# Context copied ahead of moments and picks, q and k copied by ScalarE, rows to be routed normed by ScalarE

### What does this kernel compute?

```python
def ffn(h):                                   # 8 experts, H = 176
    probs = softmax(h @ router_w.T)
    vals, idx = top_k(probs, 2); vals = vals / vals.sum(-1)
    return sum_e combine[:, e] * ((silu(gate_e(h)) * up_e(h)) @ down_e.T)

def attn(x):                                  # blocks of 128 tokens, 8 heads of 64
    q, k, v = split(causal_conv(x, conv_w, taps=3) + conv_b)     # 64 wide each
    s = (q @ wq + bq) / 8 @ (k @ wk + bk).T, causal in the block
    ctx = softmax(s) @ (v @ wv + bv)
    return (ctx @ wo + bo) @ proj_w + proj_b

x = x + 0.5 * ffn(layernorm(x))
x = x + attn(layernorm(x))
x = x + 0.5 * ffn(layernorm(x))
```

### What does the change do?

VectorE's `context` (the copy of the heads' sum out of bank F) moves from behind moments, picks and logits to right behind the residual add, which itself moves ahead of picks and places. The copy of q and k with its bias goes from VectorE to ScalarE, and the norm of the rows to be routed from GpSimd to ScalarE, at the end of ScalarE's turn.

```diff
@@ -775,12 +775,6 @@
                             pool.wait_ge(t["normed"], 4)
                         pool.tensor_scalar(ha[:, q, :], x_tile(b), arstd[:, 0:1], shift[:, 0:1], ALU.mult, ALU.add
                                            ).then_inc(t["normed"], 1)
-                    if there(i - 3) and i < TILES:
-                        b, q = i - 3, (u - 3) % GROUP
-                        pool.wait_ge(t["rstd"], i - FIRST_RSTD + 1)
-                        after(pool, t[f"sent{q}"], 32 * (b // GROUP))
-                        pool.tensor_scalar(hr[:, q, 0:D], x_tile(b), arstd[:, 1:2], shift[:, 1:2], ALU.mult, ALU.add
-                                           ).then_inc(t["routed"], 1)
                     for b in SENDS.get(i, ()):
                         q = b % GROUP
                         pool.wait_ge(t["dest"], b + 1)
@@ -862,6 +856,11 @@
                 def write_mask():
                     a.activation(SS[:, :].rearrange("p (h s) -> p h s", s=P), mask_heads[:, :, :], ACT.Copy
                                  ).then_inc(t["exp"], 1)
+
+                def queries(p):
+                    a.wait_ge(t["conv"], 2 * p + 1)
+                    a.activation(qk[p % 2], B[:, 0:2 * P], ACT.Identity, bias=convb_sb[:, 0:1], scale=1.0
+                                 ).then_inc(t["qk"], 1)
 
                 def turned_pair(p):
                     a.wait_ge(t["xT"], 2 * p + 2)
@@ -880,6 +879,7 @@
                                          scale=arstd[:, q:q + 1]).then_inc(t["normed"], 1)
                         if p == 0:
                             turned_pair(0)
+                            queries(0)
 
                 def turned(i):
                     if i == 0:
@@ -907,6 +907,8 @@
                     if there(i - 1):
                         a.wait_ge(t["vo"], i)
                         a.activation(vo[:, (u - 1) % 2, :], F[:, :], ACT.Copy).then_inc(t["vo_sb"], 1)
+                    if qk_pair(i) is not None:
+                        queries(qk_pair(i))
                     if there(i - POST):
                         b = i - POST
                         a.wait_ge(t["hrT"], b + 1)
@@ -943,10 +945,9 @@
                     if there(i) and there(i + 1):
                         a.wait_ge(t["exp"], 2 * i + 1)
                         write_mask()
-                    if there(i - 3) and i >= TILES:
+                    if there(i - 3):
                         b, q = i - 3, (u - 3) % GROUP
                         a.wait_ge(t["rstd"], i - FIRST_RSTD + 1)
-                        a.wait_ge(t["routed"], b)
                         after(a, t[f"sent{q}"], 32 * (b // GROUP))
                         a.activation(hr[:, q, 0:D], x_tile(b), ACT.Identity, bias=shift[:, 1:2], scale=arstd[:, 1:2]
                                      ).then_inc(t["routed"], 1)
@@ -1493,15 +1494,9 @@
                     sums(2, 1, 0)
                     turned_low(-2)
                     sums(3, 1, 1)
-                    queries(0)
                     root_of(moments[:, 1, :, :], 4, 2)
                     sums(4, 1, 0)
                     evict(-1)
-
-                def queries(p):
-                    v.wait_ge(t["conv"], 2 * p + 1)
-                    v.tensor_tensor(qk[p % 2], B[:, 0:2 * P],
-                                    convb_sb[:, 0:1].to_broadcast([P, 2 * P]), ALU.add).then_inc(t["qk"], 1)
 
                 def root(i):
                     root_of(moments[:, (i - 1) % 2, :, :], i - FIRST_RSTD + 1, 1)
@@ -1520,10 +1515,17 @@
                     v.scalar_tensor_tensor(out=shift[:, :], in0=m[:, :, 0], scalar=-1.0, in1=arstd[:, :],
                                            op0=ALU.mult, op1=ALU.mult).then_inc(t["rstd"], more)
 
+                def context(b):
+                    v.wait_ge(t["mha"], b + 1)
+                    v.tensor_tensor(mhaT[:, :], F[:, 0:P], mha_bias[:, 0:1].to_broadcast([P, P]), ALU.add
+                                    ).then_inc(t["mhaT"], 1)
+
                 def add_context(i):
                     b, u = i - 2, i % GROUP
                     v.wait_ge(t["out"], b + 1)
                     st.did(v.tensor_tensor(x_tile(b), x_tile(b), G[:, 0:D], ALU.add))
+                    if there(i - 1):
+                        context(i - 1)
                     st.wait()
                     v.sem_inc(t["res"], 1)
                     st.did(v.bn_stats(astats[:, 1, :], x_tile(b)))
@@ -1533,8 +1535,6 @@
 
                 def turn(i):
                     u = i % GROUP
-                    if qk_pair(i) is not None:
-                        queries(qk_pair(i))
                     if i > 0 and (there(i + COMBINE - 1) or there(i - 3)):
                         root(i)
                     if there(i):
@@ -1548,20 +1548,18 @@
                         v.tensor_tensor(vst_lo[:, :, :].rearrange("p b n -> p (b n)"), B[:, 2 * P:4 * P],
                                         vst_hi[:, :, :].rearrange("p b n -> p (b n)").bitcast(F32), ALU.subtract
                                         ).then_inc(t["qkv"], 1)
+                    if there(i - 2):
+                        add_context(i)
                     if i in PICKS and i <= TILES:
                         if PICKS[i][1] < 4:
                             compare(*PICKS[i])
                         pick(*PICKS[i])
                     if placed(i, False):
                         place(*placed(i, False))
-                    if there(i - 2):
-                        add_context(i)
                     if there(i - POST):
                         copy_logits(i - POST)
-                    if there(i - 1):
-                        v.wait_ge(t["mha"], i)
-                        v.tensor_tensor(mhaT[:, :], F[:, 0:P], mha_bias[:, 0:1].to_broadcast([P, P]), ALU.add
-                                        ).then_inc(t["mhaT"], 1)
+                    if there(i - 1) and not there(i - 2):
+                        context(i - 1)
                     if there(i + 3):
                         turned_low(i)
                     if there(i + COMBINE):
```

### What did one profiled run look like?

The page is one execution under the profiler, slowest core; times in us unless marked ns, Lnnn a source line. Parts: engine busy times, 40 slices in busy tenths (PEclk is TensorE's granted clock), DMA queues, the critical chain, the costliest instruction groups (busy, mean ns, idle before and its releaser), DMA issues. The chain is left out here.

```text
span 731.6 us, 18879 instructions
## 1 busy us (share of the span) xinstructions
PE 651.2 (89%) x5168; PEld 578.7 (79%) x5169; DVE 523.3 (72%) x1829; ACT 490.6 (67%) x1702; POOL 371.3 (51%) x418
## 2 busy tenths in 40 slices
PE   3999799999998689998998989989778999999764
PEld 3986699999997478887777878777568999999743
DVE  6588566666666577778888787878778777777553
ACT  4776566666665288887878778778545666666543
POOL 4300644444442665666877878573647444444500
PEclk9999899999999899999999999999999999999968
DMA  9940344544442321111222222110335644444199
GB/s 307 317 140 1 105 146 138 152 130 130 131 123 78 95 60 37 42 54 53 74 67 74 67 67 67 37 66 9 97 94 166 169 132 123 125 127 128 59 345 345
DMA packets 60424, 85.50 MB, mean 117 GB/s; under 512 B 10032, under 2 KB 46387, under 8 KB 60340
## 3 DMA queue, kind: packets, MB, share of 16 engines
q1 hardware_dynamic: 47332, 49.73, 22.0%
q0 software_dynamic: 13008, 34.69, 15.0%
HBM read 45.77 MB, written 37.44 MB: 114 GB/s over the span
## 5 line engine op out<-in xcount | busy, mean ns | idle before, releaser
L1811 PE MATMUL CC<-w_hi,turned_parts 128*128 x568 | 173.4, 347 | 1.0 <-DVE turned_parts L1336 1.0
L725 POOL DMA_INDIRECT shared<-h_rows,tok_i x71 | 70.1, 987 | 115.4 <-DVE tok_i L1243 42.1
L1811 PEld LDWEIGHTS CC<-w_hi,turned_parts 128*128 128x128 f32 x568 | 104.0, 190 | 1.6 <-issue 1.5
L742 POOL DMA_INDIRECT y_rows<-shared,y_dest x71 | 70.0, 986 | 68.8 <-DVE y_dest L1349 53.2
L818 ACT ACTIVATE shared<-CC 128x176 f32<-128x176 f32 x142 | 45.2, 319 | 74.2 <-PE CC L1811 74.2
L1811 PE MATMUL CC<-w_lo,turned_parts 128*128 x284 | 92.2, 325 | 0.0
L934 ACT ACTIVATE pr<-SS,nmax 128x128 f32<-128x128 f32 x256 | 90.5, 402 | 0.0
L1330 DVE TENSOR_TENSOR shared<-shared,CC 128x176 f32<-128x176 f32 x142 | 47.8, 337 | 47.6 <-ACT shared L818 45.2
L758 POOL TENSOR_TENSOR pr<-pr,prec 128x1024 f32<-128x1024 f32 x31 | 59.0, 1902 | 45.2 <-DVE prec L1572 44.6
L766 POOL DMA_INDIRECT yg<-y_rows,slot_i x64 | 62.5, 977 | 34.4 <-DMA y_rows<-shared 15.5
L789 POOL DMA_INDIRECT h_regions<-h_store,dest x64 | 64.5, 1008 | 29.7 <-issue 17.5
(11 more groups left out here) (376 smaller groups left out, 2070.6 us busy)
## 6 DMA issues: line engine op xcount, KB each, us to landing
yg<-h_regions SPq DMA_DIRECT2D x71, 129.0 KB
y_rows<-shared SPq DMA_DIRECT2D x71, 128.0 KB, 1.7
w_lo<-y_rows SPq DMA_DIRECT2D x9, 512.0 KB, 8.1
x_sb<-in_x_dram SPq DMA_DIRECT2D x8, 512.0 KB, 7.8
out_dram<-x_sb SPq DMA_DIRECT2D x16, 256.0 KB, 5.9
w_hi<-y_rows SPq DMA_DIRECT2D x7, 512.0 KB, 11.5
w_lo<-in_gupT_dram SPq DMA_DIRECT2D x2, 1408.0 KB, 12.5
shared<-tile_oh SPq DMA_DIRECT2D x32, 64.0 KB
```

What stands on the lines that cost most here:

```text
L725: pool.indirect_dma_start(out=rows[:, s % RING, 0:D], out_offset=None, in_=h_dram[:, :], in_offset=bass.IndirectOffsetOnAxis(ap=tok_i[:, s ...
L742: pool.indirect_dma_start(out=y_dram[0:TOPK * TOKENS, :], out_offset=bass.IndirectOffsetOnAxis(ap=y_dest[:, s:s + 1], axis=0), in_=y_sb[:, ...
L1811: i = pe.matmul(CC[:, 512 * (u % 2):512 * (u % 2) + GU], rows_part[:, u % 2, c * P:(c + 1) * P], weights, start=(n == 1), stop=(n == 3 * DC))
```

### What were the times without the change?

| | |
|---|---|
| time, median of 3 runs | 738.89 us (738.21 to 740.78) |
| profiled execution | 733.36 us, span 731.6 us, mean granted clock 0.973 |
| busy over the span | PE 651.2 us (89%), DVE 523.3 (72%), ACT 490.6 (67%), POOL 371.3 (51%) |
| 324 to 500 us (176 us, attention) | PE 160.89, DVE 143.49, ACT 139.16, POOL 131.62 busy, granted clock 1.00 |
| 500 to 580 us | PE 67.62, DVE 62.08, ACT 47.90, POOL 43.07 busy, granted clock 0.96 |
| 330 to 530 us, ACT idle before L902 (for moments) | 16.0 us, 18 times |
| 330 to 530 us, ACT idle before L925 (for transposes) | 24.0 us, 23 times |
| mean of one: L782 on POOL, L915 on ACT (128x256) | 553 ns, 376 ns |
| one L1503 on DVE, one L1447 on DVE | 0.42 us, 0.64 us |
| softmax norm on POOL, L758 | 1904 ns |

### What was predicted before the run?

Mostly VectorE was taken to close the turn. Some 1.8 us lost per four turns, half absorbed, left 0.9 us, 7 us for 32 at most, 5 us likeliest: 743.5 us, range 732 to 751.

### Did it help?

Slower: a run takes 3.4% more time than it did.

The changed kernel takes 763.42 us (760.8 to 764.83, 10 runs) against 738.03 us (735.14 to 742.04, 10 runs) for the kernel before: a ratio of 1.034, 95% interval 1.0316 to 1.0364. It is 25 us slower.

A forecast was written before the change was run, and what follows sets the result against it.

The forecast's parts named there:

- Turns that place, said to lose 1.0 us: On VectorE, ranks and places come behind the projection wait, so the low part of the rows starts 1.0 us later.
- Plain turns, said to lose 0.4 us: On VectorE without picks, the cost is the wait between residual add and heads' product, 0.4 us; two turns of four.
- The turn that picks, said to lose 0.4 us and win back 0.35: One turn in four: about 0.4 us lost on VectorE, 0.35 us won back by the copy of q and k.
- Half of the loss said to be absorbed, since TensorE comes earlier: Of some 1.8 us per four turns, 0.9 us remains, since TensorE arrives earlier and its own limit is near.
- ScalarE's waits, said to hold its new work: Waits for moments (16.0 us) and transposes (24.0 us) hold 0.4 us a turn, plus 0.4 us every second turn.

### Why the prediction had the direction and missed the size

Turn n is here the time between VectorE's reciprocals of tiles n-1 and n (the reciprocal is its last step of a softmax); one turn in four picks experts, the next one places them. The root is VectorE's first work of a turn, the scale of the layer norms; the low part of the rows is what the q and k convolution reads of them.

- **The main cause.** Moving VectorE's residual add and context copy ahead of the rest makes the kernel slower: that order alone, with everything else as before, takes 761.3 us against 737.5, and the whole change 763.4 against 738.0. VectorE's list decides the turn, and the new order adds idle time to it: 0.61 us for the heads' product ahead of the context copy in each turn (12.3 us in 20 waits between 330 and 530 us), and in turns that pick or place also 0.44 us for the projection ahead of the residual add, which the other turns had before. Picks, places and moments, which filled these waits, come behind them and push back the low part of the rows, the gathered rows and the reciprocal. With picks and places put back ahead of the residual add the changed kernel takes 738.6 us, with the context copy also put back 730.8.
- **Turns that place, said to lose 1.0 us.** Right: 7.99 to 8.91 us in turn 22, where the clock stays up.
- **Plain turns, said to lose 0.4 us.** Right: 7.92 to 8.38 us in turn 16. But the prediction counted two plain turns in four, and one of them is the turn behind a place, which loses 1.4 us (7.96 to 9.39 in turn 19).
- **The turn that picks, said to lose 0.4 us and win back 0.35.** The net came out (9.95 to 9.92 us in turn 17), the two terms did not: the new order of VectorE alone left that turn at 9.90 us, and the moves to ScalarE on top of it won nothing.
- **The turn behind a place, not foreseen.** The prediction let the late places delay VectorE only. GpSimd's send of the first placed tile waits for them too, ahead of the softmax norm in its list. The last step of the places starts 7.0 to 8.5 us behind the reciprocal in place of 4.6 to 5.2, so the norm starts 1.56 us behind it in place of 0.29, and VectorE's root, which fell beside the norm, takes 1.47 us in place of 0.18 and ends with it. With the sends moved behind the norm these turns take 8.54 us and the kernel 760.1; the rest of what that saved went to other collisions of VectorE with GpSimd and to the clock.
- **Half of the loss said to be absorbed, since TensorE comes earlier.** This step failed. Nothing is absorbed: the q and k convolution waits for the low part of the rows (5.4 us in 10 waits), the transposes wait for the norm (8.0 us in 9), and the earlier value product only moves TensorE's idle time to where these waits are. Without the halving the prediction's own terms gave 1.8 us for four turns, 14 us for 32; turns 20 to 23 lost 3.0 us (33.87 to 36.87), most of the difference lies in the turn behind the place.
- **The clock, not foreseen.** TensorE stood idle ahead of the rank products of a turn that picks (1.77 us in turn 17), and in three of the five turns behind such a one (14, 18 and 26, not 10 and 22) the granted clock fell (0.59 over 410 to 414 us). With eight filler products in that gap those three turns fall from 10.3 to 8.9 us and the kernel to 759.8. By the Trainium skill, TensorE: Matmul & The Clock Gate, section HAM oscillation, waits between bursts of products let the clock drop, and the burst behind the wait pays for it. The traces agree in those three turns: twelve products took 2.91 us behind the gap and 1.67 us with it filled. Why turns 10 and 22 were spared stays open; their gaps were 1.69 and 1.68 us.
- **ScalarE's waits, said to hold its new work.** Right in the main: with VectorE's old order and only the two moves to ScalarE the kernel takes 730.8 us against 738.9. Plain turns pay a little, 8.09 us for 7.92 in turn 16, where the root waits for ScalarE 0.34 us longer. The 0.35 us allowed in each turn that picks was under-sized: turn 17 falls from 9.95 to 9.12 us. The root gives 0.45 us of that; the term left out is mostly that two steps of the picks no longer run beside norms of GpSimd (0.51 and 0.43 us there, 0.19 each now). Turn 18 also falls, from 8.48 to 7.99 us, because one operation took 0.17 us and not 0.73; but turn 22 of the kernel before took 7.99 us without any move, so that gain is not shown to be the move's. On the new order the same parts win nothing, as the time they save runs into the wait for the projection.
- **What stays open.** Turns 3 to 31 account for 22.6 of the 27.0 us between the two profiled spans, and 8.2 of these lie in turns 25 to 31, of which only turn 27 was followed up (9.68 to 12.40 us, four sends ahead of its norm; 7.82 us with the sends behind it). The other 4 us lie nearly all behind turn 31, in the last picks and the second mixture, where no run isolated them. The two halves of the new order, the early context copy and the residual add ahead of picks and places, cost 7.9 and 14.4 us apart and 32.7 together, each on top of the moves to ScalarE; turn times show where the extra 10.4 us are, but the share of each mechanism in them was not measured alone.

### What carries over to other kernels?

In an in-order list the work that runs while a semaphore is awaited is free, so an operation that waits should stand behind all work that is ready; moving it forward to feed another engine pays only if that engine's gap is really what ends the turn. Before such a move, follow each result that slips back to every engine that waits for it, and to what stands behind that wait in its list. Two parts of one change can have opposite signs: here the moves to ScalarE alone made the kernel 1% faster (730.8 against 738.9 us).

### What did the runs show of the hardware?

- A VectorE operation with two inputs in SBUF that met an elementwise operation of GpSimd mostly ended just behind it, however small it was: 128 x 2 numbers took 1.47 us (422.77 to 424.24) beside a norm that ended at 424.21, and 0.18 us else; the 128 x 8 `so_far` took 0.73 us, to 407.42, with a norm that ended at 407.40, and 0.17 us else. Near ties went both ways: `so_far` started 0.15 us ahead of that norm, and at the same distance it was not held in turn 22 (441.06 us); with the sends moved, the 128 x 32 `rank` of 452.13 us took 0.19 us beside a norm of 452.07 to 452.67 us. Operations that read PSUM or have one SBUF input went on beside a norm: beside that of 402.45 to 404.35 us in the kernel before, the moments of 402.83 us (one SBUF input) took 0.42 us and the product of 403.50 us (one input in PSUM) 0.22 us. By the Trainium skill, SBUF — State Buffer, section Who interferes with whom, VectorE's second SBUF input comes through a read interface that it shares with GpSimd, as an exclusive lock, and the order of issue decides who waits. The traces agree on the waiting; which of two operations was issued first in a near tie they do not show.
- Idle pieces of TensorE of 1.64, 1.77 and, in two, 0.91 and 0.84 us in the turns that pick came ahead of a fall of the granted clock, others of 1.68 and 1.69 us in turns of the same form did not; 1.37 us did with only the context copy put back, 0.40 and 1.54 us in the kernel before did not. In the changed kernel each fall cost 1.4 us of an 8.9 us turn.
